# Reordering the beginning of a three-stage transformer block, with the layer norm's roots moved to GpSimd

### What does this kernel compute?

```python
x = x + xattn(layernorm(x), ctx)   # 16 heads of 64; LoRA of rank 32 on Wq, Wk, Wv, Wo;
                                   # 252 context rows, and 4 image tokens with a softmax of their own
x = x + attn(layernorm(x))         # causal, with a learned relative bias (10 coefficients per head)
x = x + ffn(layernorm(x))          # 256 -> 1024 -> gelu -> 256, inputs and weights block-quantised

def _layernorm(x, axis=-1, eps=1e-05):
    m = jnp.mean(x, axis=axis, keepdims=True)
    v = jnp.var(x, axis=axis, keepdims=True)
    return (x - m) / jnp.sqrt(v + eps)

def _lora(t, down, up, alpha):
    return t @ down @ up * (LORA_W * alpha[0] / RANK)
q_in = x @ Wq + _lora(x, q_down, q_up, q_alpha)
k_in = org_ctx @ Wk + _lora(org_ctx, k_down, k_up, k_alpha)
v_in = org_ctx @ Wv + _lora(org_ctx, v_down, v_up, v_alpha)

def block_quant(v, m_bits, bk):    # blocks of 32 along K, 3 bits
    *lead, K = v.shape
    vb = v.reshape(*lead, K // bk, bk)
    amax = jnp.max(jnp.abs(vb), axis=-1, keepdims=True)
    e = jnp.floor(jnp.log2(jnp.maximum(amax, tiny)))
    scale = jnp.exp2(e - m_bits)
    return (jnp.round(vb / scale) * scale).reshape(v.shape)
```

### What was edited?

Every engine's list of the beginning is reordered, and the roots move.

- Loads: the k factors first, then x, alpha, the unit matrix.
- TensorE: products of the k and v factors, keys of tile 0, the transposes of xn, keys of tile 1, then the q products; keys of tile 2 before the loop (step 0 issues none); the second-half v products after the scores of step 0. ScalarE and VectorE follow this order; VectorE casts the context first and normalises after the low part of the k weights.
- Weight quantisation: the maxima and sums of two matrices in two halves each, eight pieces, are spread over steps 4 to 11. The last sum moves from step 8 to step 11, where GpSimd's second subtraction now also stands.
- The ten-step bit root on VectorE is replaced by a power (exponent -0.5) on GpSimd, once for both tiles at the start and once per tile in stages B and C. GpSimd's list has the root of stage B's second tile between the two causal masks.

```diff
+            load_lora("k")
             sp.dma_start(X[:], d["x"].rearrange("(t p) d -> p t d", p=P)).then_inc(S["ld_x"], 16)
+            sp.dma_start(alpha[:], d["alpha"].partition_broadcast(P)).then_inc(S["ld_alpha"], 16)
             sp.dma_start(ident[:], d["ident"]).then_inc(S["ld_x"], 16)
-            load_lora("k")
-            sp.dma_start(alpha[:], d["alpha"].partition_broadcast(P)).then_inc(S["ld_alpha"], 16)
...
# GpSimd
+            def inverse_root(n):
+                part = slice(0, TILES) if n == 0 else slice((n - 1) % TILES, (n - 1) % TILES + 1)
+                pool.wait_ge(S["ln_var"], n + 1)
+                if n == 0:
+                    pool.wait_ge(S["minus_half_ready"], 1)
+                pool.tensor_tensor(rstd[:, part], var[:, part], minus_half[:, part], ALU.pow).then_inc(S["rstd_ready"], 1)
...
             split_ctx(0)
+            inverse_root(0)
             query_zeros(1)
...
-                if i == 10:
+                if i == 11:
+                    inverse_root(1)
                     finish_weights(1)
             stage_b_zeros()
             causal(0)
+            inverse_root(2)
             causal(1)
+            inverse_root(3)
+            inverse_root(4)
...
# ScalarE
             first_loads()
-            xnT_copy()
             weight_high("k", 0, wk_hi, a_wk, "wk_hi_ready")
             key_copy(0)
+            xnT_copy()
             weight_high("v", 0, wv_hi, a_wv, "wv_hi_ready")
             key_copy(1)
+            value_copy(0)
+            key_copy(2)
+            value_copy(1)
             query_copy(0)
-            value_copy(0)
+            value_copy(2)
             image_copy(0)
-            value_copy(1)
+            value_copy(3)
             image_keys_copy(0)
-            value_copy(2)
+            exps(0)
             weight_high("v", 1, wv_hi, a_wv, "wv_hi_ready")
-            exps(0)
-            value_copy(3)
...
# VectorE: the root
                 variances([t], TILES + t)
-                bit_root(slice(t, t + 1))
+                dve.wait_ge(S["rstd_ready"], 2 + t)
                 normalise(bxn[:], t).then_inc(S["bxn_ready"], 1)
...
# VectorE: the beginning
+            ctx_high(0)
             first_norm()
             scale_alpha()
-            ctx_high(0)
             merge("k", 0)
             merge("k", 1)
             keys_low(0)
+            first_normalise()
             merge("v", 0)
             merge("v", 1)
+            key_low(0)
             values_low()
-            key_low(0)
+            key_low(1)
             merge("q", 0)
             merge("q", 1)
-            key_low(1)
+            key_low(2)
             query_low(0)
...
# VectorE: weight quantisation in the steps, ahead of maxima(i + 1)
                 if i == 5:
-                    weight_maxima(0, 0)
+                    weight_maxima(0, 1)
                 if i == 6:
                     weight_units(0)
                     weight_sums(0, 0)
                 if i == 7:
-                    hidden_bias()
+                    weight_sums(0, 1)
+                if i == 8:
                     weight_maxima(1, 0)
-                if i == 8:
-                    add_bias("a", 1)
+                if i == 9:
+                    weight_maxima(1, 1)
                     weight_units(1)
-                    weight_sums(1, 0)
+                if i == 11:
+                    weight_sums(1, 1)
...
# VectorE: behind maxima(i + 1)
                 if i == 5:
-                    weight_maxima(0, 1)
+                    add_bias("a", 1)
                 if i == 6:
-                    weight_sums(0, 1)
                     query_low(2)
-                if i == 7:
-                    weight_maxima(1, 1)
                 if i == 8:
-                    weight_sums(1, 1)
+                    hidden_bias()
+                if i == 9:
+                    weight_sums(1, 0)
...
-                if i + 2 < STEPS:
+                if i and i + 2 < STEPS:
                     key_low(i + 2)
-                if i == 2:
-                    add_bias("a", 0)
                 if i == 4:
+                    add_bias("a", 0)
                     merge("o", 2)
                     merge("o", 3)
+                    weight_maxima(0, 0)
...
# TensorE
             lora_product("k", 0)
             lora_product("k", 1)
-            first_transposes()
             lora_product("v", 0)
             lora_product("v", 1)
+            keys(0)
+            first_transposes()
+            keys(1)
             lora_product("q", 0)
             lora_product("q", 1)
-            keys(0)
             values(0)
-            keys(1)
+            keys(2)
+            values(1)
             queries(0)
-            values(1)
+            values(2)
             image_products(0)
-            values(2)
+            values(3)
             image_keys(0)
+            scores(0)
             lora_product("v", 2)
             lora_product("v", 3)
-            values(3)
-            scores(0)
...
-                if i + 2 < STEPS:
+                if i and i + 2 < STEPS:
                     keys(i + 2)
```

More of the change, by code:

```diff
@@ L64 @@
 TINY = 2.0 ** -126
-RSQRT_GUESS = 0x5F1FFFF9
-RSQRT_SLOPE, RSQRT_TOP = 0.703952253, 2.38924456
 MERGES = [("k", 0), ("k", 1), ("v", 0), ("v", 1), ("q", 0), ("q", 1), ("v", 2), ("v", 3), ("k", 2), ("k", 3),
@@ L107, in build @@
         rstd = sb("rstd", [P, TILES])
-        newton = sb("newton", [P, TILES])
-        newton2 = sb("newton2", [P, TILES])
+        minus_half = sb("minus_half", [P, TILES])
         bias_o = sb("bias_o", [P, D])
@@ L210, in build @@
             ipa_full ipa_done vipa_in0 vipa_in1
-            ln_stats ln_aggr ln_var ln_step xn_ready xnT_full xnT_done
+            minus_half_ready ln_stats ln_aggr ln_var rstd_ready xn_ready xnT_full xnT_done
             ctx_hi_ready ctx_lo_ready ctx_split k_full k_hi_ready k_done v_full v_done q_full q_hi_ready q_done kipa_hi_ready kipa_done
@@ L431, in c_hidden_rounded @@
                 take_rounding_off(pool, 0, h)
+            def inverse_root(n):
[4 more added lines that the diff above has]
+                pool.tensor_tensor(rstd[:, part], var[:, part], minus_half[:, part], ALU.pow).then_inc(S["rstd_ready"], 1)
             fill = pool.to_reg(NEG)
+            pool.memset(minus_half[:], -0.5).then_inc(S["minus_half_ready"], 1)
+            pool.memset(ones[:], 1.0).then_inc(S["ones_c"], 1)
             pool.memset(fcrow[:], 0.0).then_inc(S["fcrow_zero"], 1)
             query_zeros(0)
-            pool.memset(ones[:], 1.0).then_inc(S["ones_c"], 1)
             split_ctx(0)
+            inverse_root(0)
             query_zeros(1)
@@ L667, in _ @@
         def _(dve):
[L668 to L674, removed]
             def variances(tiles, first):
@@ L679, in variances @@
                     dve.wait_ge(S["ln_stats"], first + n + 1)
-                    then("ln_aggr", dve.bn_aggr(mv[:, t, :], stats[:, t, :]))
+                    dve.bn_aggr(mv[:, t, :], stats[:, t, :]).then_inc(S["ln_aggr"], 1)
                 part = slice(tiles[0], tiles[-1] + 1)
[L682 to L707, removed]
+                dve.wait_ge(S["ln_aggr"], first + len(tiles))
+                dve.tensor_scalar(var[:, part], mv[:, part, 1], EPS, None, ALU.add).then_inc(S["ln_var"], 1)
             def normalise(dst, t):
@@ L722, in first_norm, with first_normalise @@
                 variances(range(TILES), 0)
-                bit_root(slice(0, TILES))
+            def first_normalise():
+                dve.wait_ge(S["rstd_ready"], 1)
                 for t in range(TILES):
@@ L931, in c_input @@
                 variances([t], 2 * TILES + t)
-                bit_root(slice(t, t + 1))
+                dve.wait_ge(S["rstd_ready"], 4 + t)
                 normalise(cxn[:], t).then_inc(S["cxn_ready"], 1)
```

### What did one profiled run look like?

The page is one execution under the profiler, slowest core; times in us unless marked ns, Lnnn a source line. Parts: engine busy times, 40 slices in busy tenths (PEclk is TensorE's granted clock), DMA queues, the critical chain, the costliest instruction groups (busy, mean ns, idle before and its releaser), DMA issues.

```text
span 202.9 us, 3422 instructions; the slowest of 8 cores (198.4 to 202.9 us)
## 1 busy us (share of the span) xinstructions
PE 168.5 (83%) x1239; PEld 124.5 (61%) x1240; DVE 131.9 (65%) x372; ACT 81.3 (40%) x193; POOL 35.8 (18%) x59
## 2 busy tenths in 40 slices
PE   0079596787999999959899999999989999983764
PEld 0033383246767777846688888888758996661232
DVE  0485512057496577999998858573537958668991
ACT  2011313254555632743554677162223442625321
POOL 6031000342052000062080042000040040000210
PEclk9999997896999999996999999999999999999555
DMA  5998999401920003950000002402402500000001
GB/s 121 224 261 210 314 228 234 148 2 20 317 84 3 3 0 110 363 206 1 5 3 0 3 2 68 146 0 104 95 13 102 108 4 2 0 3 0 0 0 52
DMA packets 14550, 18.05 MB, mean 89 GB/s; under 512 B 5531, under 2 KB 9891, under 8 KB 14534
## 3 DMA queue, kind: packets, MB, share of 16 engines
q1 hardware_dynamic: 13990, 16.78, 28.2%
q10 hardware_dynamic: 544, 1.05, 2.5%
HBM read 16.45 MB, written 1.32 MB: 88 GB/s over the span
## 4 chain that ended last, share of the span: by engine, by line
PE 63%; DVE 20%; DMA 5%; ACT 4%; issue 4%; SPq 2%; DVEq 0%
PE bank L1172 9%; PE bank L1156 8%; PE bank L1226 7%; DMA factors_q<-in_lora_q 5%; PE bank L1187 4%; PE bank L1219 4%; PE bank L1299 4%; PE bank L1313 4%; PE bank L1324 3%; PE bank L1140 3%; PE bank L1201 2%; DVE w_raw L849 2%; DVE w_amax L837 2%; PE bank L1114 2%; PE bank L1097 2%
## 5 line engine op out<-in xcount | busy, mean ns | idle before, releaser
L487 ACT ACTIVATE kT_hi<-bank 128x504 fp32r<-128x504 f32 x16 | 9.5, 592 | 38.7 <-PE bank L1156 38.6
L1187 PE MATMUL bank<-kT_hi,qbd_hi 128*128 128x256 f32 x32 | 10.5, 329 | 5.2 <-DVE kT_lo L762 3.3
L515 ACT ACTIVATE pr<-bank,negmax 128x252 f32<-128x252 f32 x32 | 14.6, 464 | 0.0
L795 DVE TENSOR_SCALAR pr<-pr,rinv 128x252 f32<-128x252 f32 x32 | 14.2, 486 | 0.6
L762 DVE TENSOR_TENSOR kT_lo<-bank,kT_hi 128x504 fp32r<-128x504 f32 x16 | 10.8, 675 | 5.0 <-ACT kT_hi L487 4.9
L1172 PE MATMUL bank<-wv_hi,ctx_hi 128*128 128x512 f32 x16 | 8.7, 544 | 6.0 <-ACT v L494 3.4
L1219 PEld LDWEIGHTS bank<-pT,v 128*64 128x64 f32 x256 | 9.1, 142 | 6.3 <-issue 5.4
L1097 PE MATMUL bank<-factors_k 32*128 32x512 f32 x8 | 3.2, 888 | 11.2 <-DMA factors_k<-in_lora_k 11.2
L416 POOL TENSOR_TENSOR w_q<-w_raw,w_unit 128x2048 bf16<-128x2048 f32 x2 | 7.3, 3648 | 24.4 <-DVE w_raw L849 24.4
L1219 PE MATMUL bank<-pT,v 128*64 128x64 f32 x256 | 11.4, 234 | 0.1
L424 POOL TENSOR_SCALAR_AFFINE_SELECT ex<-ex 64x1024 f32<-64x1024 f32 x4 | 4.6, 1142 | 37.8 <-DMA ex<-z_scratch 37.6
(11 more groups left out here) (168 smaller groups left out, 436.6 us busy)
## 6 DMA issues: line engine op xcount, KB each, us to landing
w_ipa<-in_W_ipa SPq DMA_DIRECT2D x4, 384.0 KB, 16.1
a_wv<-in_Wv SPq DMA_DIRECT2D x2, 512.0 KB, 13.0
a_wq<-in_Wq SPq DMA_DIRECT2D x2, 512.0 KB, 15.1
a_wo<-in_Wo SPq DMA_DIRECT2D x1, 1024.0 KB, 17.8
w_raw<-in_w_fc SPq DMA_DIRECT2D x1, 1024.0 KB, 6.6
w_raw<-in_w_proj SPq DMA_DIRECT2D x1, 1024.0 KB, 8.7
b_wq<-in_b_Wq SPq DMA_DIRECT2D x1, 1024.0 KB, 7.2
b_wk<-in_b_Wk SPq DMA_DIRECT2D x1, 1024.0 KB, 9.2
```

The source lines that it names most:

```text
L515: m = act.activation(pr[q][:, b, 0:ORG], s_view[q][:, b, 0:ORG], ACT.Exp, bias=negmax[q][:, 0, b:b + 1], accum_out=sums[q][:, 0, b:b + 1])
L795: dve.tensor_scalar(pr[q][:, b, 0:ORG], pr[q][:, b, 0:ORG], rinv[q][:, 0, b:b + 1], None, ALU.mult)
L1187: m = pe.matmul(s_view[i % 2][:, b, :], q[n % 2][:, p].rearrange("p b h n -> p b (h n)")[:, b, :], key[i % RING][:, b, :], start=(k == 0), ...
```

### How long did it take before?

| | before |
|---|---|
| time, median of 3 | 204.79 us (203.81 to 204.8) |
| profiled execution | 204.4 us |
| its span, slowest core | 202.9 us |
| TensorE matmuls busy | 168.5 us (83%) |
| VectorE busy | 131.9 us (65%) |
| ScalarE busy | 81.3 us (40%) |
| GpSimd busy | 35.8 us (18%) |
| TensorE busy, 47 to 60 us / 60 to 80 / 80 to 90 / 90 to 97 | 13.00 / 19.89 / 7.90 / 6.03 us |
| chain that ended last | TensorE 63%, VectorE 20%, DMA 5%, ScalarE 4% |

### What happened to the run time?

New time over old: 1.063, so slower.

The changed kernel takes 216.38 us (median; 216.08 to 217.12) against 204.3 us for the kernel before on the same chip: ratio 1.063, 95% interval 1.055 to 1.071. It is 12 us slower; 200.8 us and a gain were forecast.

The account below looks back on a forecast made before the run. TensorE's matmul stream was taken as the bound between about 47 and 183 us, VectorE as the chain in the tail; -3.5 - 3.5 + 2.5 - 1.3 + 1.8 = -4.0 us gave 200.8 us, between 197.5 and 204.5.

Parts of the forecast that it names:

- The start: Start of the kernel: first key product at 14.5 to 15 us instead of 18.8, value split keeping its own chain; -3.5 us.
- The middle: Around step 8: smaller weight-quantisation pieces win back 3.5 of 4.7 us of TensorE rests and half-clock stretch; -3.5 us.
- Step 11: Last weight sum just ahead of GpSimd's 3.65 us subtraction; TensorE gets the result at 121.2 instead of 118.7 us; +2.5 us.
- Slowing of VectorE by the subtraction: Strongest way to slower: VectorE slowed during GpSimd's long subtraction, step 11 wait 5 us, start gives only 1; 206 us.
- Powers in stage B: Second tile's root queued behind the causal mask on GpSimd; TensorE gets the tile near 151.4 instead of 149.6 us; +1.8 us.
- Powers in the tail: Last norm on the chain: VectorE's 2.0 us ten-step root replaced by an estimated 0.7 us GpSimd trip; -1.3 us.

### Why was the prediction wrong?

The main cause of the outcome is where two instructions of GpSimd stand, in a list that it works through strictly in order. The last weight sum on VectorE had been moved from step 8 to step 11, and GpSimd's second subtraction, which needs it, stood ahead of the key columns for the scores of step 12 (the 8 columns of the image tokens, which GpSimd writes into every key tile). With that sum two steps and the subtraction one step earlier the kernel took 209.3 us instead of 216.4, 7.1 less. And the layer norm's inverse root for stage B's second tile, now a power on GpSimd, stood behind the causal mask; ahead of it the kernel took 211.7 us, 4.7 less. Both together gave 11.3 (to 205.0), practically the whole 12 us loss; the kernel before took 204.3. Of the first loss the order of the list is only a part. With the subtraction put behind those key columns, and the sum left in step 11, the kernel took 215.8 us, no clear gain, because TensorE then waited for the late subtraction at the next instruction that needs it. What the start had won was lost in the same way: with the key columns ahead of the value weights' subtraction as well, the kernel took 202.2 us, and with the second-half value weights merged ahead of the first scores, as the kernel before had it, 196.5.

Step by step, with means over the eight cores where a stretch is given:

- **The start, forecast -3.5 us, measured +1.0.** The first key product was to begin at 14.5 to 15 us instead of 18.8, and did, at 14.99 us on the slowest core. The time to the first scores fell from 41.0 to 35.5 us, more than forecast. The step that failed is what came behind: I named the chain of the second-half value split and charged half a microsecond for it. It took everything. The second scores came 10.2 instead of 3.7 us after the first, because two 8-element columns that they need stood on GpSimd behind a subtraction of 2.35 us. That waited 6.6 us for the high copies of weights whose factor products had been put behind the first scores. The two experiments at the start show that the gain was there to be had: 205.0 to 196.5 us.
- **The middle, forecast -3.5 us, measured -0.7.** Spreading the weight quantisation in smaller pieces was to remove two rests of TensorE and the slow stretch after them. The 2.26 us rest before the scores of step 8 did shrink, to 1.14. But the first subtraction came later, at 90.50 instead of 87.86 us, and the scores of step 9 were ready earlier, so they now rested 1.87 us behind it, where it had been 1.00, with a slower stretch after (a key tile of 1.99 us in the chain, 1.16 at full clock). From the second scores to those of step 11 the mean is 65.0 us against 65.6, and one key tile (1.16 us at full clock) had been moved out of it. The smaller pieces won nothing. No experiment took this part by itself, so its cause is read from the trace and not shown by a run.
- **Step 11, forecast +2.5 us, measured +8.2.** The late subtraction was to hold the transposes of the weights from 118.7 to 121.2 us. Its own sum, 117.5 - 1.3 + 1.2 + 3.65, gives 121.05, and the subtraction did end at 121.12. The place was right and the price was not. TensorE stopped earlier, at the scores of step 12, for the key columns behind the subtraction: 5.90 us of rest from 115.73. Then came a stretch with the granted clock at 0.60, in which the scores took 1.62 us and the keys 2.13 (0.71 and 1.16 at full clock). Two terms were left out: what stands behind the subtraction in GpSimd's list, and the slower clock after a rest. With the subtraction put behind those columns the rest did move to the transposes and was 3.57 us, again with slower products (0.63 us for 0.40) after it.
- **Slowing of VectorE by the subtraction**, named as the way to a slower time, with a wait of 5 us at step 11 and 1 us won at the start. The wait at step 11 did come, with 5.90 us, and the start won nothing at all, but neither by this mechanism. VectorE had no work while the subtraction ran (from 117.40 to 123.29 us), and the scores started 0.10 us after the last key column. In the kernel before VectorE was slowed, to 3.03 us for 0.61, and TensorE kept going.
- **Powers in stage B, forecast +1.8 us, measured +4.6.** The mechanism was right: the root behind the mask. Its size was not. On the slowest core the rest was 3.29 us: the mask ended 2.2 us after TensorE was ready (158.53 against 156.36), where it had been 1.0 in the kernel before, and root and normalisation came on top. The chain of z copy, store, loads and mask took 13.3 us (145.19 to 158.53) and 12.0 before. The rest also dropped the clock, to 0.58 in the window behind it, so the coefficients took 2.08 us for 1.16; of the 4.6 us, 2.9 are the rest and 1.7 what lies behind it. With the root ahead of the mask both parts went.
- **Powers in the tail, forecast -1.3 us, measured -1.5.** Right: from the variance to the normalised tile there are 0.7 us instead of 2.1 (a power of 0.55 us on GpSimd), as the forecast's estimate of 0.7 for the trip had it, and the last stretch fell from 20.2 to 18.7 us.

These terms add up to the measured difference: +1.0 - 0.7 + 8.2 + 4.6 - 1.5 = 11.6 us, the mean span of the cores having gone from 200.9 to 212.5.

Two errors made most of it. At the start and in step 11 a wait was priced only for the instruction that needs the result, not for those behind it in the same list. In step 11 and stage B a rest was priced without the slower clock after it.

The Trainium skill, TensorE: Matmul & The Clock Gate, section "Architectural detail: the array is 16× 32×32, not 1× 128×128", says that GpSimd takes its instructions strictly first in, first out. The trace agrees: the columns of steps 12 to 14 ran one after the other from 121.06 us, straight after the subtraction, with no wait between them. The same page, section "What's actually happening", says that the half-rate clock is the default and activity lifts it. The windows agree, with 0.60 behind the 5.90 us rest and 0.58 behind the 3.29 us one, and products at full rate again (0.40 us) from 127.4 us on.

### What carries over to other kernels?

When an instruction is moved in the list of an otherwise idle engine, look at what stands behind it and who needs that, not only at its own consumer: 0.4 us of key columns held TensorE for 7.3 and 5.9 us. Move the producer of a late instruction early enough: that gave 7.1 us here. Putting what waits behind everything that is already ready helps only up to the next consumer: at step 12 it shortened the rest from 5.90 to 3.57 us, which the time does not show, and at the start it gave 2.8 us. Price a rest of a busy TensorE with the slower stretch behind it: in steps 11 and 12 5.9 us of rest cost 8.2.

### What did the runs show of the hardware?

TensorE's rests of 7.31, 5.90 and 3.29 us in the middle of the stream were each followed by a stretch of lower granted clock (0.71 from 46 to 54 us, 0.60 from 121 to 127, 0.58 from 160 to 168); the stop of 1.14 us at step 8 was not (the keys behind it took 1.15 us), while the one of 1.87 us was. The level changed inside a run of equal matmuls: behind the 1.87 us rest the five products of one key tile took 0.78, 0.63, 0.63, 0.57 and 0.40 us.

VectorE's two subtractions for wk_lo, next to GpSimd's wv_lo subtraction, took 3.02 us together, where the same pair for the first half took 1.35 us at 13.58 us, with GpSimd at rest. In the timeline of the changed kernel:

```profile
43.16 3.02 DVE L733 TENSOR_TENSOR wk_lo<-a_wk,wk_hi 128x512 fp32r<-128x512 f32 x2 [0.42 <-ACT wk_hi L484]
```

The 8-element column behind GpSimd's subtraction took 0.65 us and 0.19 elsewhere, so the slowing goes both ways. The two normalisations of the kernel before that took 3.03 us beside the weights' subtraction, and 0.61 without it, are another case. The Trainium skill, SBUF — State Buffer, section "SBUF: two separate sides", calls the port pair that VectorE and GpSimd share an exclusive lock, held for the whole instruction. The trace nearly agrees: VectorE's pair ended at 46.18, 1.15 us after the end of GpSimd's subtraction at 45.03, so most of its own 1.35 us lies behind it.

The same program reached its first scores between 31.2 and 38.0 us on different cores of one execution of the changed kernel, and the kernel before between 38.6 and 43.0. The time is that of the slowest core, so a cut of a microsecond in a later stretch can be hidden by such a spread; means over the eight cores show it.
